# Attention values from stacked high and low parts: one batch per matmul instead of two, four passes' worth of rows in two

**Trace summary.** How to read it: one execution, slowest core, us unless ns; L and a number is a source line. 1 busy time by engine, 2 the same in 40 slices (tenths; PEclk the granted TensorE clock), 3 DMA queues, 4 the chain that set the end, 5 groups by cost and what they waited for, 6 DMA issues and landing times.

```text
span 1049.1 us, 25162 instructions
## 1 busy us (share of the span) xinstructions
PE 1003.9 (96%) x9679; PEld 674.4 (64%) x9679; DVE 930.1 (89%) x2176; ACT 562.6 (54%) x852; POOL 534.9 (51%) x676
## 2 busy tenths in 40 slices
PE   7888999999999999999999999999999999999865
PEld 6645666666666666666666666666666666666733
DVE  5887787789999999999999999999999998898695
ACT  3644455546555565555655555555555555655344
POOL 3143654455555555555656555555555544444444
PEclk9999999999999999999999999999999999999989
DMA  9335344333335323343434334434334332232201
GB/s 352 136 77 104 64 64 64 64 59 49 69 69 75 75 61 77 79 73 64 66 69 74 73 76 63 79 79 66 63 68 74 63 63 55 43 55 57 46 1 36
DMA packets 221941, 77.18 MB, mean 74 GB/s; under 512 B 202928, under 2 KB 218880, under 8 KB 221312
## 3 DMA queue, kind: packets, MB, share of 16 engines
q1 hardware_dynamic: 221664, 75.54, 36.3%
q10 hardware_dynamic: 160, 0.04, 0.0%
HBM read 22.06 MB, written 4.19 MB: 25 GB/s over the span
## 4 chain that ended last, share of the span: by engine, by line
PE 83%; DVE 4%; POOL 2%; issue 2%; ACT 2%; DMA 1%; POOLq 0%; SPq 0%; DVEq 0%
PE bank L986 29%; PE bank L1072 14%; PE bank L1037 14%; PE bank L1023 8%; PE bank L1055 8%; PE bank L1096 2%; PE bank L1158 2%; PE bank L1168 2%; DMA p_T<-probs_h 1%; PE bank L1257 0%; PE bank L1139 0%; PE bank L1298 0%; PE bank L1243 0%; DVE v_l L1767 0%; PE bank L1296 0%
## 5 line engine op out<-in xcount | busy, mean ns | idle before, releaser
L1391 ACT ACTIVATE q_h<-bank,vecs 128x512 f16<-128x512 f32 x128 | 88.0, 687 | 202.9 <-PE bank L986 202.8
L1637 POOL TENSOR_TENSOR scores<-scores,row_inv 128x512 f32<-128x512 f32 x63 | 65.7, 1042 | 145.8 <-DVE row_inv L2019 145.7
L1072 PE MATMUL bank<-wo_h,a_h 128*128 128x256 f16 x480 | 130.8, 273 | 0.7 <-issue 0.6
L1072 PE MATMUL bank<-wo_h,a_l 128*128 128x256 f16 x480 | 130.8, 273 | 0.0
L1072 PE MATMUL bank<-wo_l,a_h 128*128 128x256 f16 x480 | 130.8, 273 | 0.0
L1767 DVE TENSOR_TENSOR v_l<-bank,v_h 128x512 f16<-128x512 f32 x128 | 87.8, 686 | 29.4 <-ACT v_h L1409 29.4
L1992 DVE SCALAR_TENSOR_TENSOR k_l<-bank,vecs,k_h 128x512 f16<-128x512 f32 x128 | 95.3, 744 | 15.5 <-ACT k_h L1413 15.5
L1413 ACT ACTIVATE k_h<-bank,vecs 128x512 f16<-128x512 f32 x128 | 87.6, 684 | 39.8 <-PE bank L986 39.8
L1055 PE MATMUL bank<-p_T,v_h 128*128 128x128 f16 x1024 | 100.4, 220 | 6.5 <-issue 6.5
L1023 PE MATMUL bank<-k_h,q_h 128*128 128x64 f16 x1024 | 103.8, 193 | 0.5 <-issue 0.4
L1023 PE MATMUL bank<-k_l,q_h 128*128 128x64 f16 x1024 | 103.8, 193 | 0.0
(11 more groups left out here) (382 smaller groups left out, 3094.2 us busy)
## 6 DMA issues: line engine op xcount, KB each, us to landing
x_ring<-in_x_dram SPq DMA_DIRECT2D x32, 128.0 KB, 2.7
inputs<-in_ctx_dram SPq DMA_DIRECT2D x30, 128.0 KB, 2.3
out_dram<-y_out SPq DMA_DIRECT2D x27, 128.0 KB, 1.7
raw_k<-in_L_xattn_ki_w_dram SPq DMA_DIRECT2D x4, 512.0 KB, 6.3
raw_q<-in_L_xattn_q_w_dram SPq DMA_DIRECT2D x4, 512.0 KB, 11.3
raw_v<-in_L_xattn_vi_w_dram SPq DMA_DIRECT2D x1, 2048.0 KB, 18.2
factors<-f_block SPq DMA_DIRECT2D x112, 16.0 KB, 1.8
x_ring<-in_L_xattn_nq_s_dram SPq DMA_DIRECT2D x1, 1024.0 KB, 10.9
```

Source lines behind the costliest of these rows:

```text
L1072: mm = pe.matmul(bank_o[:, 0:DIM], a[:, quad % 2, h, s * P:(s + 1) * P], w[:, head * DIM:(head + 1) * DIM], start=h == 0 and i == 0, stop= ...
L1391: act.activation(q_h[:, j % 2, :, half], product_bank(j, "q")[:].rearrange("p (b t) -> p b t", t=SEQ), ACT.Identity, bias=vecs[:, j:j + 1] ...
```

**Starting point.**

| | before |
|---|---|
| median of 3 runs (lowest, highest) | 1047.46 us (1045.02, 1047.52) |
| the profiled execution, its span | 1051.02 us, 1049.1 us |
| TensorE busy | 1003.9 us (96%) |
| VectorE busy | 930.1 us (89%) |
| ScalarE busy | 562.6 us (54%) |
| GpSimd busy | 534.9 us (51%) |
| share of TensorE in the chain that ended last | 83% |
| transposes of the probabilities between 501 and 521 us, issue to landing | 4.2 to 4.3 us |
| last start of a values' matmul in that stretch | 516.9 us |
| TensorE's waits between 200 and 900 us | 0.2 us in all |

**Task.**

```python
q = rms_norm(x @ q_w + q_b, nq_s).reshape(B, S, H, D)
k_img = rms_norm(img_ctx @ ki_w + ki_b, nki_s).reshape(B, -1, H, D)
v_img = (img_ctx @ vi_w + vi_b).reshape(B, -1, H, D)
scores = jnp.einsum("bshd,blhd->bhsl", q, k_img) / sqrt(D)   # 64 queries x 64 keys per batch and head
attn = softmax(scores, axis=-1)
out = jnp.einsum("bhsl,blhd->bshd", attn, v_img)              # the product that changes
x = x + out.reshape(B, S, H * D) @ o_w + o_b
x = x + ffn(layernorm(x))    # layer norm, quantised up, gelu, quantised down, residual
```

**Modification.** The high and the low part of one batch's values (64 keys each) are stacked on the 128 partitions, so that one matmul contracts high and low together, and the probabilities stand twice (`in_copies`, `for_copies`), once for each part. A head's product becomes 16 matmuls of 64 columns (8 batches, a high and a low part of the probabilities) in place of 12 of 128 columns (4 pairs of batches, 3 passes). The stack needs halves on other partitions: ScalarE copies the high part of partitions 64 to 127 into the second batch's stack, and two DMAs per pair of heads (`move_values`) carry the low parts, staged by VectorE in what was `y_out`. ScalarE and GpSimd write whole tiles of 1024 columns of probabilities instead of 512 strided ones. The two transposes count on one semaphore. GpSimd adds the result in place in `x_ring`, and the store and the later load wait accordingly. The low by low product is now in the sum too.

```diff
-        v_h, v_l = sb("v_h", [P, 2, BLOCKS, 512], F16), sb("v_l", [P, 2, BLOCKS, 512], F16)
+        v_both = sb("v_both", [P, 2, BLOCKS, 2, 512], F16)
+        v_low = k["y_out"][:].rearrange("p a d -> p (a d)").bitcast(F16).rearrange("p (i n) -> p i n", i=2)
...
-        p_T = sb("p_T", [P, 2, 2, BLOCKS, 2, P], F16)
+        p_T = sb("p_T", [P, 2, 2, 2 * BLOCKS, P], F16)
...
-        def by_half(ap):
-            return ap[:].rearrange("p (b c t) -> p b c t", c=4, t=SEQ)[:, :, 0:4:3, :]
-
-        def halves_of(ap):
+        def in_copies(ap):
             return ap[:].rearrange("p (b i t) -> p b i t", i=2, t=SEQ)
+
+        def for_copies(ap):
+            return ap[:].rearrange("p (b t) -> p b t", t=SEQ).unsqueeze(2).to_broadcast([P, 2 * BLOCKS, 2, SEQ])
...
+                def move_values(turn, u, pair):
+
+                    n = at_tile(turn, HEADS, QUAD * u + 2 * pair + 1)
+                    sp.wait_ge(v_hi, 2 * (n.value + 1))
+                    sp.wait_ge(v_lo, n.value + 1)
+                    low = low_stages(turn, u, pair)
+                    blocks = slice(2 * pair, 2 * pair + 2)
+                    sp.dma_start(v_both[SEQ:P, u % 2, blocks, 0, :], low[0:SEQ, :, :]).then_inc(v_moved, 16)
+                    sp.dma_start(v_both[0:SEQ, u % 2, blocks, 1, :], low[SEQ:P, :, :]).then_inc(v_moved, 16)
...
                         turn_probs(at_tile(turn, 8, 2 * u - 1))
+                        move_values(turn, u, 0)
...
                             turn_probs(at_tile(turn, 8, 2 * u))
-                        b, _, v = block_of(turn, u, -7)
+                        move_values(turn, u, 1)
...
-                    need(pe, ph_turned, pair, n_pairs, 16)
-                    need(pe, pl_turned, pair, n_pairs, 16)
-                    need(pe, v_lo, quad_end, n_heads)
+                    need(pe, p_turned, pair, n_pairs, 32)
+                    pe.wait_ge(v_moved, moved_count(quad_end + 1))
...
                 def values(bank_a, u, s):
-                    for b in range(BLOCKS):
-                        for i, (v, p) in enumerate(passes(v_h, v_l, 0, 1)):
-                            mm = pe.matmul(bank_a[:, b * P:(b + 1) * P], v[:, u, b, s * HEAD:(s + 1) * HEAD],
-                                           p_T[:, s // 2, p, b, :, (s % 2) * SEQ:(s % 2 + 1) * SEQ], start=i == 0, stop=i == 2)
+                    for b in range(2 * BLOCKS):
+                        for part in range(2):
+                            mm = pe.matmul(bank_a[:, b * SEQ:(b + 1) * SEQ], v_both[:, u, b // 2, b % 2, s * HEAD:(s + 1) * HEAD],
+                                           p_T[:, s // 2, part, b, (s % 2) * SEQ:(s % 2 + 1) * SEQ], start=part == 0, stop=part == 1)
...
-                            act.activation(by_half(probs_h), halves_of(probs), ACT.Identity).then_inc(probs_hi, 1)
+                            act.activation(in_copies(probs_h), for_copies(probs), ACT.Identity).then_inc(probs_hi, 1)
...
-                            act.activation(v_h[:, u % 2, s, :], product_bank(j, "v")[:], ACT.Identity).then_inc(v_hi, 1)
+                            act.activation(v_both[:, u % 2, s, 0, :], product_bank(j, "v")[:], ACT.Identity).then_inc(v_hi, 1)
...
+                        if n.exists(n_heads):
+                            need(act, v_hi, n, n_heads, 2, 1)
+                            act.activation(v_both[SEQ:P, u % 2, s, 1, :], v_both[SEQ:P, u % 2, s, 0, :], ACT.Identity).then_inc(v_hi, 1)
...
-                        pool.tensor_tensor(y_out[:, u % 2, :], res[:], ring(block_turn, u), ALU.add).then_inc(y_done, 1)
+                        x_b = ring(block_turn, u)
+                        pool.tensor_tensor(x_b, res[:], x_b, ALU.add).then_inc(y_done, 1)
...
-                            pool.tensor_tensor(by_half(probs_l), halves_of(probs), by_half(probs_h), ALU.subtract).then_inc(probs_lo, 1)
+                            pool.tensor_tensor(in_copies(probs_l), for_copies(probs), in_copies(probs_h), ALU.subtract).then_inc(probs_lo, 1)
...
+                def values_low(turn, n, j):
+                    u, s = j // QUAD, j % QUAD
+                    need(dve, v_hi, n, n_heads, 2, 1)
+                    if s % 2 == 0 and n.value >= 4:
+                        dve.wait_ge(v_moved, moved_count(n))
+                    low(low_stage(turn, u, s), product_bank(j, "v")[:], v_both[:, u % 2, s, 0, :], v_lo)
```

More of the change, by code:

```diff
@@ L597, in main @@
         x_ring, late, ff_area = k["x_ring"], k["late"], k["ff_area"]
-        y_out, g_tmp = k["y_out"], k["g_tmp"]
+        g_tmp = k["g_tmp"]
         ln_stats, ln_mv, ln_rstd = sb("ln_stats", [P, 6], F32), sb("ln_mv", [P, 2], F32), sb("ln_rstd", [P, 1], F32)
@@ L648, in main @@
         q_hi, k_hi, v_hi, av_hi, exp_done = (sem(n) for n in ("q_hi", "k_hi", "v_hi", "av_hi", "exp_done"))
-        ph_turned, pl_turned = sem("ph_turned"), sem("pl_turned")
+        p_turned, v_moved = sem("p_turned"), sem("v_moved")
         g_turned, diag_set = sem("g_turned"), sem("diag_set")
@@ L752, in late_slot, with low_stage, low_stages, moved_count @@
             return turn.first * HEADS + j if turn.first < 2 else -1
-        def by_half(ap):
-            return ap[:].rearrange("p (b c t) -> p b c t", c=4, t=SEQ)[:, :, 0:4:3, :]
-        def halves_of(ap):
+        def in_copies(ap):
             return ap[:].rearrange("p (b i t) -> p b i t", i=2, t=SEQ)
+        def for_copies(ap):
+            return ap[:].rearrange("p (b t) -> p b t", t=SEQ).unsqueeze(2).to_broadcast([P, 2 * BLOCKS, 2, SEQ])
+        def low_stage(turn, u, s):
+            if turn.first == 0 and u == 0 and s < 2:
+                return p_T[:, 1, 0, :, :].rearrange("p b t -> p (b t)")[:, s * 512:(s + 1) * 512]
+            return v_low[:, s % 2, :]
+        def low_stages(turn, u, pair):
+            if turn.first == 0 and u == 0 and pair == 0:
+                return p_T[:, 1, 0, :, :].rearrange("p b t -> p (b t)").rearrange("p (i n) -> p i n", i=2)
+            return v_low[:, :, :]
+        def moved_count(n):
+            return 32 * (n.value // 2)
         def value_bias(j):
@@ L888, in load @@
                         return
-                    need(sp, y_done, b + -RING, n_blocks)
+                    if (b + -RING).exists(n_blocks):
+                        sp.wait_ge(stored[u % 2], half_count(b + -RING, u % 2))
                     need(sp, ln_step, b + -BLOCKS, n_blocks, LN_STEPS, 1)
@@ L906, in turn_probs @@
                     need(sp, av_mm, pair + -2, n_pairs, 2)
-                    if pair.first == 0:
-                        sp.wait_ge(zeroed, 7)
-                    for part, (half, ready, done) in enumerate(((probs_h, probs_hi, ph_turned), (probs_l, probs_lo, pl_turned))):
+                    if pair.first == 1:
+                        sp.wait_ge(v_moved, 32)
+                    for part, (half, ready) in enumerate(((probs_h, probs_hi), (probs_l, probs_lo))):
                         need(sp, ready, pair, n_pairs)
-                        sp.dma_start_transpose(p_T[:, pair.first % 2, part, :, :, :].rearrange("p b i t -> p (b i) t"),
-                                               half[:]).then_inc(done, 16)
+                        sp.dma_start_transpose(p_T[:, pair.first % 2, part, :, :], half[:]).then_inc(p_turned, 16)
+                def move_values(turn, u, pair):
[6 more added lines that the diff above has]
+                    sp.dma_start(v_both[0:SEQ, u % 2, blocks, 1, :], low[SEQ:P, :, :]).then_inc(v_moved, 16)
                 def spread_factors(b, block_turn, u):
@@ L960, in body @@
                             turn_probs(at_tile(turn, 8, 2 * u))
-                        b, _, v = block_of(turn, u, -7)
+                        move_values(turn, u, 1)
+                        b, block_turn, v = block_of(turn, u, -7)
                         if b.exists(n_blocks) and b.first != late_z.first:
                             need(sp, y_done, b, n_blocks)
-                            sp.dma_start(out_rows[bass.ds(b.value * P, P), :], y_out[:, v % 2, :]).then_inc(stored[v % 2], 16)
+                            sp.dma_start(out_rows[bass.ds(b.value * P, P), :], ring(block_turn, v)).then_inc(stored[v % 2], 16)
                 turns(sp, body)
@@ L969, in _ @@
                     need(sp, y_done, b, n_blocks)
-                    sp.dma_start(out_rows[b.value * P:(b.value + 1) * P, :], y_out[:, b.value % 2, :]).then_inc(stored[b.value % 2], 16)
+                    sp.dma_start(out_rows[b.value * P:(b.value + 1) * P, :], ring(late_turn, b.value % BLOCKS)).then_inc(stored[b.value % 2], 16)
                 for d in range(BLOCKS + 1):
@@ L1224, in d_values @@
                     n = n_heads - QUAD + s
-                    pe.wait_ge(ph_turned, 16 * (n // 2 + 1))
-                    pe.wait_ge(pl_turned, 16 * (n // 2 + 1))
-                    pe.wait_ge(v_lo, n_heads)
+                    pe.wait_ge(p_turned, 32 * (n // 2 + 1))
+                    pe.wait_ge(v_moved, 16 * n_heads)
                     if s == 0:
```

(32 more changed lines are left out.)

**After the run.** The edit cost 1.3% of the run time.

The changed kernel took 1059.85 us (median of 4, 1057.3 to 1064.04) against 1047.38 us for the kernel before (median of 4 here): a ratio of 1.0128, with a 95% interval of 1.0092 to 1.0165. The profiled execution took 1059.17 us, its span is 1057.4 us.

A forecast was written before the change was run, and what follows sets the result against it. The prediction took TensorE to bound the kernel where the change acts. From 1047.5 us it took off 25.6 us for the shorter values' product and added 9 us of new waits: about 1031 us, range 1020 to 1050 us.

The forecast's parts named there:

- 25.6 us of TensorE's time saved: Values' product on TensorE: 0.20 us less for each of 128 heads, 25.6 us in all.
- 9 us of new waits: Part of the saving expected lost to new waits, partly at values' products, partly at VectorE: 9 us.
- The cut of TensorE's work: Values' product per head: 16 matmuls of 64 columns at 29 ns, 0.47 us in place of 0.67 us.
- VectorE's small room: VectorE, busy 188.9 us from 500 to 700 us, has 11 us of room, so its waits for ScalarE count more.
- whole allowance: The 9 us put down to new waits at values' products and at VectorE.
- Its 2.9%: TensorE's part was to shrink by some 2.9%, or 5.8 us in 200 us.
- the last arrival: Transpose ahead of a values' product: out about 1.5 us later, landing about 516.1 us, product starting about 516.2 us.
- the way to a slower kernel: Probabilities, transposes and queued moves land after TensorE's turn: 0.5 us in each of 64 pairs, 32 us, about 1054 us; slower 0.15.

**Why the prediction was wrong.**

The forecast was 1031 us, from 25.6 us of TensorE's time saved and 9 us of new waits. The kernel took 1059.85 us.

- **The cut of TensorE's work was right.** A head's product was forecast at 0.47 us in place of 0.67 us, from the 29 ns per 64-column matmul that the scores show; the trace after has it at 0.47 us for 16 matmuls. The Trainium skill ("TensorE: Matmul & The Clock Gate", section "Back-to-back issue gap") gives about 60 cycles, an issue floor of about 25 ns, as the gap of a single matmul of 1 to 64 columns; the trace, with a weight load before each, is near that at 29 ns.
- **The failed step is the size of the new waits: 9 us were forecast, 38 us came** (1059.85 - 1047.38 + 25.6). They have two parts, of 9 and 26 us, and a rest of 3 us.
- **Waits for VectorE take back 9 us of the saving by themselves.** With nothing but TensorE's 16 short matmuls put into the kernel before (and the low part of the values left out of them), it took 1030.72 us against 1047.03 us, so 16.3 of 25.6 us. VectorE, busy for 188.9 of 200 us before, is busy for 191.7 of 200 us there, and TensorE stops some 0.36 us in 22 places until VectorE's low part of the query is out of the bank that the output block is to fill. The forecast had named VectorE's small room; this part alone is as large as its whole allowance. Its 2.9% for the cut in TensorE's part is 2.7% by the trace (0.20 of 7.29 us per head); no term of its sum hangs on that. By its busy time VectorE has an estimated 6.8 us of work per head against TensorE's 7.1 us, so it is single low parts that come late in its order, and what delays them stays open.
- **The main cause of the slower kernel is the delivery of the operands for the values' product, by doubled probabilities and moves together.** With the moves taken out and the probabilities written once, the changed kernel took 1033.77 us against 1045.85 us for the kernel before beside it; with both in, 1059.85 us. That is 26 us, and with TensorE's cut in place it turns a gain of 12 us into a loss of 12.5 us. "Moves" are the two DMAs per pair of heads that carry low parts of the values to the other 64 partitions. The chain is: high part of the probabilities on ScalarE (1.06 us, was 0.63), low part on GpSimd (2.13 us, was 1.16), its transpose, and behind it in the same queue two moves of low parts. In the stretch that the trace shows, the last move lands at about 518.8 us. TensorE was through with all work ahead of the product at 517.6 us, stood for 1.19 us, and started at 518.82 us, together with VectorE, whose stage that same move set free.
- **Why the allowance was too small.** The forecast reckoned the last arrival at the transpose's landing: 1.5 us later than before, just in time. That part was fair: in the stretch that ends with TensorE's turn at 517.6 us the transpose lands at 517.2 us, 0.4 us ahead of TensorE's turn. It put the two moves issued after it at nothing; the second one lands 3.0 us after its issue, 1.5 us behind the transpose, and the forecast did not say that VectorE writes its two-block stage again only after they land. Its sentence on the way to a slower kernel had this chain, moves queued behind transposes and a landing after TensorE's turn, with 1054 us, and slower was put at 0.15. But it had a wait of 0.5 us at every one of 64 pairs; the trace has stops ahead of a product in 10 places from 200 to 900 us, 9.5 us in all and up to 1.7 us each.
- **The two costs do not add, they share one slack.** The moves alone cost 7.9 us, the doubled probabilities alone 6.8 us, both 26.1 us. From head 16 to head 112 they cost 3.7, 0.6 and 15.2 us, and there lies the whole excess of 11 us. There each alone mostly fits in the slack between delivery and use, and the two together do not. TensorE's stops ahead of the product agree: none with the doubled probabilities alone, 2.6 us with the moves alone, 9.5 us with both (200 to 900 us).
- **Where the loss lies in time.** Against the kernel before with only TensorE's short matmuls, the span of the changed one is 28.8 us longer: 7.2 us by head 16, 14.9 us from head 16 to 112, 3.2 us to head 127 and 3.5 us in the tail. At the start it is the doubled probabilities: with them alone head 16 starts at 167.1 us, with the moves alone at 161.7 us, with neither at 161.6 us. In the tail the product stands 3.4 us for a low part's transpose of the last pairs, beside a stop of 3.7 us that has its like (3.6 us) without the additions.
- **What did not cost.** ScalarE's copy of the high part is worth about 1 us, less than the runs scatter: with 75 of its 80 us of work left out the changed kernel took 1058.9 us. VectorE's stall at its stage is worth some 4 us: with moves that read other data, so that VectorE never waits for them, it took 1055.89 us.
- **An earlier issue of the moves does not mend it.** Issued from ScalarE's queue, as soon as VectorE was done, they made the kernel slower still, 1067.97 us: by their medians the moves landed in 4.2 us instead of 2.5 us, and the low parts' transposes in 4.8 us instead of 3.1 us. How much of this loss is the overlap of the transfers, and how much ScalarE's own time for waiting and issuing, was not separated. The Trainium skill ("DMA: Bandwidth & Descriptors", section "Issuing engines are not separate DMA queues") says that DMAs begun by different engines run on the same 16 DMA engines and interleave, and that only the sequencer's time is saved. The trace agrees with that: next to each other both kinds took 1.7 us longer.

What stays open: a deeper stage for VectorE that keeps the true data was not tried. The 3 us between the changed kernel without both additions (1033.77 us) and the kernel before with only the short matmuls (1030.72 us) were not divided; by the heads' starts they lie ahead of head 16 (161.6 against 159.0 us).

**What to carry to other kernels.**

In a pipeline in which two engines are within some per cent of each other, a cut on the first may be taken back in part by waits for the second (9 of 26 us here): put the cut alone into the old kernel and time it before building what it needs. An operand's path has one slack, from its last arrival to its use. Add up everything new on that path, DMA landings included, before calling any piece free: here two pieces of 7 to 8 us each cost 26 us together. And an early issue on a second queue was no gain here, where the transfers that it then overlapped were themselves awaited.

**What the runs showed of the hardware that was not expected.**

- A transfer of 128 KB inside SBUF and a DMA transpose next to each other both land later. Moves issued together with the transposes of the low parts landed in 4.2 us (2.5 us when issued behind them), these transposes in 4.8 us (3.1 us); all are medians of a whole run.
- ScalarE's copy of 64 partitions by 512 float16 within SBUF takes 0.63 us, as long as its pass over 128 partitions by 512 float32 within SBUF in the same kernel (0.63 us): with 512 columns each, half the partitions saved nothing.
- A matmul of 64 columns with its own weight load repeats every 29 ns, one of 128 columns every 56 ns (0.67 us for 12), so that here the shape of half the width cost half the time.
